# A vision tower on one core: a whole-row fifth product step, direct token sums, and pixel squares summed by TensorE

### What is the reference?

```python
x_cat = x + four copies shifted by 8 pixels on the diagonals
t = patches(x_cat)                                   # 196 tokens x 768
mu, var = mean(t), var(t)                            # per token
h = ((t - mu) * rsqrt(var + EPS) * gamma + beta) @ W.T + b
qkv = layernorm(h) @ qkv_weight.T                    # 12 heads of 16
o = softmax(ln(q) * SCALE @ ln(k).T) @ v
h = h + o @ proj_weight.T
y = layernorm(h)
scores = softmax(mean(y, tokens) @ Wg.T)             # three experts, the best one is used
e = argmax(scores)
out = h + scores[e] * (gelu(y @ W1[e] + b1[e]) @ W2[e] + b2[e])
```

### What does the change do?

- In the q, k and v products, the fifth step (low half of the trailing channels times the weights) takes 128 rows in place of 64: the stacked high and low weights, so that the product of the two low halves is added. The expert part keeps its fifth step (`tail_half` 0).
- GpSimd folds the six chunks of squares once, to three; TensorE sums the three chunks, accumulating in PSUM: three matmuls for each half of the tokens in place of one.
- ScalarE writes the sums of the normed tokens (for the expert scores) straight into the column of the image; VectorE's copy and its semaphore go.
- VectorE's step is numbered one image later, in the same order; the layout of `gate_sum` is turned.

```diff
-        token_sum = take(128, NKC)
-        gate_sum = take(128, B, NKC)
+        gate_sum = take(128, NKC, B)
...
-        xsq_sum = take(128, G)
+        xsq_sum = take(128, 3, G)
...
-            sp.wait_ge(gate_summed, B)
+            sp.wait_ge(y2T_high, B)
...
                 wait(pool, square_sums_ready, im.upto(d - 1))
                 wait(pool, xsq_ready, im.upto(d))
-                pool.tensor_tensor(xsq[:, 0:3], xsq[:, 0:3], xsq[:, 3:6], ALU.add).then_inc(xsq_fold[0], 1)
-                wait(pool, xsq_fold[0], im.upto(d))
-                pool.tensor_tensor(xsq[:, 0], xsq[:, 0], xsq[:, 1], ALU.add).then_inc(xsq_fold[1], 1)
-                wait(pool, xsq_fold[1], im.upto(d))
-                pool.tensor_tensor(xsq_sum, xsq[:, 0], xsq[:, 2], ALU.add).then_inc(xsq_summed, 1)
+                pool.tensor_tensor(xsq_sum, xsq[:, 0:3], xsq[:, 3:6], ALU.add).then_inc(xsq_summed, 1)
...
-                wait(act, gate_summed, im.upto(d - 1))
+                at = n if isinstance(n, int) else act.snap(n)
                 for k in range(NKC):
+                    sums = gate_sum[:, k, at:at + 1] if isinstance(n, int) else gate_sum[:, k, bass.ds(at, 1)]
                     last = act.activation(y2T[s][:, k, 0], W[:, k * G:(k + 1) * G], ACT.Copy,
-                                          scale=S_ACT, accum_out=token_sum[:, k:k + 1])
+                                          scale=S_ACT, accum_out=sums)
...
-            @of_image
-            def gate_sums(im, d):
-                n = im.index + d
-                at = n if isinstance(n, int) else dve.snap(n)
-                dst = gate_sum[:, at, :] if isinstance(n, int) else gate_sum[:, bass.ds(at, 1), :].rearrange("p o k -> p (o k)")
-                wait(dve, y2T_high, im.upto(d))
-                dve.tensor_copy(dst, token_sum).then_inc(gate_summed, 1)
-
             def step(im):
-                gate_sums(im, -2)
-                low_qk(im, 2, 0)
-                low_qk(im, 2, 1)
-                token_stats(im, 3)
+                low_qk(im, 1, 0)
+                low_qk(im, 1, 1)
+                token_stats(im, 2)
...
-            def model_product(dst, left, right, tail):
+            def model_product(dst, left, right, tail_half, tail):
...
-                steps = ((0, 0, 0, LEAD), (0, 1, 0, LEAD), (1, 0, 0, LEAD), (0, 1, 1, 2 * TAIL), (1, 0, 1, tail))
+                steps = ((0, 0, 0, LEAD), (0, 1, 0, LEAD), (1, 0, 0, LEAD), (0, 1, 1, 2 * TAIL), (1, tail_half, 1, tail))
...
                 for j in range(2):
-                    last = pe.matmul(X[0:T, 2 * (D + 1) + j:2 * (D + 1) + j + 1],
-                                     xsq_sum[:, j * T:(j + 1) * T], ones[:, 0:1], start=True, stop=True)
+                    for c in range(3):
+                        last = pe.matmul(X[0:T, 2 * (D + 1) + j:2 * (D + 1) + j + 1],
+                                         xsq_sum[:, c, j * T:(j + 1) * T], ones[:, 0:1], start=(c == 0), stop=(c == 2))
...
-                                     lambda a, b, k, rows: qkv_w[rows, b, k, cols], TAIL)
+                                     lambda a, b, k, rows: qkv_w[rows, b, k, cols], 1, 2 * TAIL)
...
-                                         lambda a, b, k, rows: x2[s_x][rows, k, a], B1_LOW + 1)
+                                         lambda a, b, k, rows: x2[s_x][rows, k, a], 0, B1_LOW + 1)
```

More of the change, by code:

```diff
@@ L250, in build_vit @@
         xsq_ready = sem("xsq_ready")
-        xsq_fold = [sem(f"xsq_fold{n}") for n in range(2)]
         xsq_summed = sem("xsq_summed")
@@ L293, in build_vit @@
         y2T_split = sem("y2T_split")
-        gate_summed = sem("gate_summed")
         h1_saved = [sem(f"h1_saved{n}") for n in range(2)]
@@ L1053, in step @@
-            def step(im):
-                gate_sums(im, -2)
-                low_qk(im, 2, 0)
-                low_qk(im, 2, 1)
-                token_stats(im, 3)
[L1058 to L1086, removed]
+            def step(im):
+                low_qk(im, 1, 0)
+                low_qk(im, 1, 1)
+                token_stats(im, 2)
+                queries(im, 1, 0)
+                turn_a(im, -1)
+                tokens(im, 2)
+                low_y2(im, -2)
+                queries(im, 1, 1)
+                turn_o(im, 0, 1)
+                turn_o(im, 0, 0)
+                low_y(im, 2)
+                residual(im, -1)
+                stats_tokens(im, 2)
+                sum_qk(im, 2, 0)
+                sum_qk(im, 2, 1)
+                root_qk(im, 2, 0)
+                root_qk(im, 2, 1)
+                stats_h1(im, -1)
+                root_qk(im, 2, 2)
+                root_qk(im, 2, 3)
+                turn_o(im, 0, 2)
+                root_qk(im, 2, 4)
+                norm_attn(im, 0)
+                root_qk(im, 2, 5)
+                root_qk(im, 2, 6)
+                root_qk(im, 2, 7)
+                root_qk(im, 2, 8)
+                root_qk(im, 2, 9)
+                root_qk(im, 2, 10)
+                norm_qk(im, 2, 0)
+                norm_qk(im, 2, 1)
+                low_a(im, 0)
@@ L1097, in _ @@
             dve.wait_ge(proj_ready, B)
-            dve.wait_ge(gate_summed, B)
+            dve.wait_ge(y2T_high, B)
             gates = [0]
@@ L1384, in _ @@
             over_images(pe, step)
-            pe.wait_ge(gate_summed, B)
+            pe.wait_ge(y2T_high, B)
             pe.wait_ge(h1_ready, B)
             for k in range(NKC):
-                last = pe.matmul(X[0:B, 0:E], gate_sum[k * TAIL:128, :, k], gate_w[k * TAIL:128, k], start=(k == 0), stop=(k == NKC - 1))
+                last = pe.matmul(X[0:B, 0:E], gate_sum[k * TAIL:128, k], gate_w[k * TAIL:128, k], start=(k == 0), stop=(k == NKC - 1))
             last.then_inc(logits_ready, 1)
```

### What did one profiled run look like?

One profiled execution on the slowest core, in us unless ns is written; L12 is line 12 of the kernel. 1 busy time (PEld: TensorE's weight loads), 2 busy tenths in 40 slices (PEclk: granted clock), 3 DMA queues, 4 the chain that ended last, 5 costly groups with the idle time before them and its releaser, 6 DMA issues.

```text
span 1456.6 us, 44485 instructions
## 1 busy us (share of the span) xinstructions
PE 1368.5 (94%) x14888; PEld 1119.7 (77%) x14888; DVE 1173.4 (81%) x3457; ACT 1029.3 (71%) x2377; POOL 843.5 (58%) x914
## 2 busy tenths in 40 slices
PE   5899999999999999999999999998739999999998
PEld 3577777777777777777777777776529999999998
DVE  5478888888888888888888888888756777777776
ACT  1378888888888888888888888887634555555554
POOL 5678888888888888888888888886110000000000
PEclk8699999999999999999999999999768999999999
DMA  5242242232232332332332332331122333333332
GB/s 181 74 131 93 92 136 90 93 133 90 94 132 90 101 125 90 106 120 90 110 116 90 115 111 90 120 118 43 37 63 76 85 92 80 90 86 84 90 81 79
DMA packets 76575, 142.66 MB, mean 98 GB/s; under 512 B 10887, under 2 KB 59241, under 8 KB 76491
## 3 DMA queue, kind: packets, MB, share of 16 engines
q1 hardware_dynamic: 76524, 142.02, 31.1%
HBM read 109.86 MB, written 32.11 MB: 97 GB/s over the span
## 4 chain that ended last, share of the span: by engine, by line
PE 65%; DVE 21%; issue 7%; ACT 5%; SPq 1%; POOL 1%; DVEq 1%; DMA 0%; ACTq 0%; POOLq 0%
PE bank L1205 22%; PE bank L1425 13%; PE bank L1292 5%; PE bank L1231 5%; PE bank L1331 5%; PE bank L1343 5%; PE bank L1309 4%; PE bank L1254 3%; ACT arena L656 2%; DVE arena L875 2%; DVE arena L964 2%; DVE bank L923 2%; DVE bank L993 2%; PE bank L1356 2%; ACT arena L643 2%
## 5 line engine op out<-in xcount | busy, mean ns | idle before, releaser
L1205 PE MATMUL bank<-arena 128*128 128x196 f16 (+5 forms) x3200 | 431.8, 271 | 6.1 <-DVE arena L916 3.1
L689 ACT ACTIVATE arena<-bank 98x392 f32<-98x392 f32 x768 | 341.4, 503 | 48.9 <-PE bank L1309 48.4
L1205 PEld LDWEIGHTS bank<-arena 128*128 128x128 f16 (+3 forms) x3200 | 296.3, 108 | 100.2 <-issue 56.2
L1231 PE MATMUL bank<-arena 128*98 128x193 f32 x1536 | 289.9, 339 | 5.3 <-ACT arena L670 3.9
L1231 PEld LDWEIGHTS bank<-arena 128*98 128x98 f32 x1536 | 248.6, 169 | 26.8 <-issue 14.8
L1425 PE MATMUL bank<-arena 128*98 128x192 f16 x2304 | 221.0, 246 | 0.0
L1425 PEld LDWEIGHTS bank<-arena 128*98 128x98 f16 x2304 | 198.8, 124 | 0.0
L526 POOL TENSOR_TENSOR arena<-arena 128x1260 f32<-128x1260 f32 x64 | 182.6, 2853 | 9.8 <-DMA arena<-in_own 9.8
L776 ACT ACTIVATE arena<-arena 128x392 f16<-128x392 f32 x192 | 101.8, 530 | 104.0 <-PE bank L1425 103.9
L545 POOL TENSOR_TENSOR arena<-arena 128x1176 f32<-128x1176 f32 x64 | 171.5, 2680 | 0.4
L1331 PE MATMUL bank<-arena 98*32 98x196 f32 x3072 | 156.7, 337 | 2.5 <-issue 2.5
(11 more groups left out here) (120 smaller groups left out, 2247.2 us busy)
## 6 DMA issues: line engine op xcount, KB each, us to landing
arena<-in_opposite SPq DMA_DIRECT2D x64, 675.0 KB, 4.0
arena<-in_own SPq DMA_DIRECT2D x64, 588.0 KB, 5.4
h_scratch<-arena SPq DMA_DIRECT2D x64, 147.0 KB
arena<-h_scratch SPq DMA_DIRECT2D x64, 147.0 KB
out<-arena SPq DMA_DIRECT2D x64, 147.0 KB
y_scratch<-arena SPq DMA_DIRECT2D x128, 49.0 KB, 4.5
y_scratch<-arena SPq DMA_DIRECT2D x64, 98.0 KB, 4.2
arena<-y_scratch SPq DMA_DIRECT2D x64, 98.0 KB, 2.5
```

The source lines that it names most:

```text
L689: last = act.activation(prob[h], S[h % 2][0:T, 0:2 * G], ACT.Exp, scale=HD ** 0.5 / (S_QK * S_QK))
L1205: last = pe.matmul(dst, left(x_half, w_half, chunk, slice(0, rows)), right(x_half, w_half, chunk, slice(0, rows)), start=(n == 0), stop=(n ...
L1231: last = pe.matmul(X[0:T, j * (D + 1):(j + 1) * (D + 1)], xcat[s][:, c, j * T:(j + 1) * T], tok_full[:, c], start=(c == 0), stop=(c == CB ...
```

### What were the times without the change?

| what | value |
|---|---|
| time, median of 3 runs | 1457.08 us (1456.9 to 1458.92) |
| the profiled execution: its time, its span | 1458.4 us, 1456.6 us |
| TensorE matmul busy | 1368.5 us, 94% |
| TensorE weight load busy | 1119.7 us, 77% |
| VectorE busy | 1173.4 us, 81% |
| ScalarE busy | 1029.3 us, 71% |
| GpSimd busy | 843.5 us, 58% |
| mean granted TensorE clock | 0.968 |

### What was predicted before the run?

The prediction took TensorE to bound the image loop: -35 us from the products, +38 us for the squares, -11 us from the filled wait make -8 us, so 1449 us, range 1434 to 1468 us, with a 0.52 chance of faster.

### Faster or slower?

The edit hardly moved the run time (-0.38%).

The kernel after takes 1450.63 us (1450.24 to 1454.42), the one before 1457.36 us on the same chip. The ratio is 0.9962, with a 95% interval from 0.9951 to 0.9973: 6.7 us less. The profiled execution of the kernel after took 1454.42 us, with a span of 1452.3 us.

What follows compares the result with a forecast made beforehand.

Steps and rivals of the forecast that it cites:

- The two large terms: Image loop on TensorE: 35 us gained in the q, k, v products against 38 us added by the squares.
- TensorE's wait for VectorE: Ahead of the query/key transposes, some 13 us over 64 images; added square passes fill it first, about 11 us back.
- The squares: Squares step goes from 4 to 12 TensorE passes; eight added at 0.075 us are 0.6 us an image, 38 us in all.
- The products: Full-row fifth step in q, k, v products saves 0.28 us for each pair, 0.55 us an image, 35 us in all.
- the price of handing the change of row count on to the scores: Second product of each pair hands its switch to the 64-row scores and loses its overlap; 0.28 us counted for each pair.
- the weight load's idle time: Ahead of the change of row count in the products, the weight load waits 0.3 us, three times an image.
- Off the path: GpSimd's two small folds and VectorE's copy are off the path; the shorter folds only free slack.

### Why was the prediction right in its total, and what stood behind it?

The kernel was forecast at 1449 us and took 1450.63 us. The main cause of the gain is the whole-row fifth step of the q, k and v products: it is worth 32 us where the new squares are in place (1482.5 us with the squares alone, 1450.4 us with all), and the eight added square passes, which cost 25.5 us by themselves, give back most of that. With the fifth step alone the kernel took 1436.7 us, 14 us less than with the whole change. The total was right partly by luck: the products saved less for each image than forecast, and the start of the run, which the forecast did not price, made up for it.

- **The two large terms.** The forecast weighed 35 us of gain in the products against 38 us for the squares, less 11 us that the squares would take out of TensorE's wait for VectorE. The squares alone cost 25.5 us, near the forecast's 38 - 11 = 27 us, and the wait of 7.9 us in 600 us was gone: this step was right. The fifth step alone gained only 20.3 us, because part of its saving made TensorE wait longer for VectorE (14.7 us in 600 us). The two alone add up to 5 us slower; together with the token sums they are 6.7 us faster. Of this difference of 12 us, 8 us lie in the 58 images of the loop: the squares lengthened the period by 0.37 us without the fifth step and by 0.23 us with it (15.287 to 15.518 us), as the added passes stand right ahead of the longer wait and fill it. The other 4 us lie in the start and the drain and are not set apart.

- **The squares.** Forecast at 0.6 us an image. Alone they lengthened the period by 0.37 us (15.534 to 15.907 us) and used up the wait of 0.20 us (7.9 us over 39 images): 0.57 us, or 0.07 us for each of eight passes. Right.

- **The products, mis-sized.** Forecast at 0.55 us an image, with 0.28 us for each of the two groups. From the start of the q and k products to the second scores behind it took 3.53 us before and 3.14 us after: 0.39 us. The periods agree: where the squares are in place, the fifth step takes 0.39 us off an image (15.907 to 15.518 us). The q and k part gave 0.26 us, close to the forecast; the v part only 0.13 us, though its ten matmuls shrank by 0.39 us as well. Behind the v products the weight load of the scores, which followed without a gap before, now stands idle for 0.30 us. The profile puts this down to ScalarE's exponential, which has to read the scores before and ends about 0.05 us before the load; the gap of 0.29 us ahead of the first scores, where a change of row count stands alone, is as long, so which of the two holds the second scores is open. The step that failed is the price of handing the change of row count on to the scores: it was taken to be the same behind both groups, and what else the second scores wait for was not asked. The forecast also read the weight load's idle time as 0.3 us three times an image; in the image shown it is twice 0.29 us and once 0.17 us, all in the q and k products.

- **The loop.** With the measured sizes an image changes by -0.39 + 0.57 - 0.20 = -0.02 us, and the period fell by 0.016 us (15.534 to 15.518 us). So the loop gave 1 us of the 6.7 us, where the forecast had all of its 8 us come from the images.

- **The start of the run, which the forecast left out.** The first attention projection starts at 83.8 to 88.3 us in the four traces with the fifth step on more than 64 rows and at 90.3 to 94.4 us in the three with 64 rows. At the half granted clock the first products took 4.98 us in place of 6.18 us, and the clock was at 0.96 or more from 45 to 55 us in place of 0.55 to 0.61, so the patch products behind them took 4.15 us in place of 6.72 us. These two make 3.8 us of the 5.3 us by which the first projection came earlier, most of the measured gain. With the squares in place in both, it came at 94.4 us without the whole-row fifth step and at 87.5 and 88.1 us with it: 6 to 7 us that made up for most of the mis-sized products. That the shorter products make the clock rise earlier is what seven of seven traces have in common; no run set the clock apart from the products. The three traces with 64 rows differ by 4 us among themselves, and the one with the token sums alone came at 90.3 us with no gain in time, so a part of the earlier start may be chance.

- **What costs in the 64-row step** is going down to 64 rows, not the rows left out and not any change of row count: with the fifth step on 97 rows the kernel took 1452.6 us, with the same period (15.521 us) and the same groups of ten (1.79 and 1.03 us) as with 128. Before, the weight load idled 0.29 us ahead of each 64-row step of the q and k products and 0.17 us behind the first. The Trainium skill says in "TensorEngine Tiling (Array Packing)", Key Properties, that a change of tiling mode drains TensorE; the idle loads fit that, if a 64-row step is such a change, which no run here shows by itself. Its price is not in the page: here a group of ten with two such steps took 0.39 us longer.

- **Off the path, as forecast:** the direct token sums and VectorE's renumbered step alone took 1457.5 us against 1457.0 us. GpSimd's two dropped folds gave nothing that shows: with the squares alone its wait for VectorE rose from 75.3 to 117.2 us in 600 us, and the first projection came at 94.4 us, not earlier than the 92.8 us of before. In the whole kernel VectorE even waits for TensorE's longer sums (28.9 us in 600 us).

- **Open:** the drain of the image part took 80.1 us in one trace of the kernel after and 84.0 us in the other, with the half-clock stretches in other places; so some 4 us between single executions are not the change's.

### What carries over to other kernels?

Two changes to one pipeline are not the sum of their prices: a saving on the engine that is nearly the limit may fall into its next wait, and work added just ahead of that wait is then cheaper: the squares cost 25.5 us alone and 14 us behind the fifth step. Cheaper is not free, so try each part of a change without the others: here the fifth step alone was the faster kernel. Pad a step of 64 rows between full-row matmuls to the full row (97 rows did as well here) where the extra rows can hold something harmless, and before you count a shorter group as time, look at what the group behind it waits for. Price the start of the run by itself: here the granted clock was at half for part of it.

### What was not expected of the hardware?

- TensorE treats 97 rows like 128: groups of ten of 1.79 us with either, against 2.18 us with a step of 64.
- A one-column f32 matmul with 98 columns of weights costs 0.98 / 12 = 0.08 us a pass, about as much as an f16 matmul of 192 columns (1.03 us for ten with the tail of the last). The Trainium skill says in "TensorEngine Tiling (Array Packing)", Instruction Overhead, that a matmul has about 60 cycles of overhead, so that one column costs what sixty do; at 2.4 GHz that would be an estimate of 0.025 us for the matmul without its weight load. The measurement decides: the twelve weight loads of these passes take 1.19 us together, longer than the passes' 0.98 us. That the loads set the pace fits these rows; no run shows it by itself.
- From 45 to 55 us TensorE was busy for 9.09 us at a granted clock of 0.57 with 38 matmul records, and for 7.31 us at 0.96 with 66 when only the fifth step was changed: at half clock the busy time hides that less is done.
